# Moving one TensorE turn by half a slot, and the layer norm's pieces by a few places, in a four-stage attention kernel

### What does this kernel compute?

```python
x = x + attn_a(layernorm(x))     # stage 0: causal, with biases
x = x + ffn(layernorm(x))        # stage 1: "split"
x = x + attn_b(layernorm(x))     # stage 2: rotary
x = x + ffn(layernorm(x))        # stage 3: "split" again

def ffn(x):                      # cut
    q, k, v = split(x @ W_qkv)
    sim = mean over heads of cos(q_guide, q), scaled to 0..1
    pos = sim > 0.9              # two classes of tokens
    # each token attends to its own class and to the 5 register tokens;
    # the registers attend once to each class, and take the mean:
    reg_out = (x_pos[:, :5] + x_neg[:, :5]) * 0.5
    return concat(reg_out, tok_out) @ W_proj + b_proj
```

### Which lines change?

`xo` goes from the end of slot 7 to the middle of slot 8. Two statistics pieces and their combination (`T`) go one or two places ahead: the third from (7, 0) to (6, 3), the fourth from (7, 1) to (7, 0), the combination from (7, 2) to (7, 1). The normalised tiles go from (8, 1), (8, 2), (8, 3), (9, 0) to (8, 0) to (8, 3). A pair is (slot, maximum after which the piece runs).

```diff
 TURNS_LATER = {
...
     6: ([("sh", 0, 2)], [("out", -1, 1)]),
-    7: ([("og", 0, 0)], [("xo", 0, 0)]),
+    7: ([("og", 0, 0)], []),
+    8: ([("xo", 0, 0)], []),
     9: ([("nx", -1, 0)], [("nx", -1, 1)]),
...
-NXT_STATS_AT = {(6, 0): 0, (6, 2): 1, (7, 0): 2, (7, 1): 3, (7, 2): T}
-NXT_NORMALISE_AT = {(8, 1): 0, (8, 2): 1, (8, 3): 2, (9, 0): 3}
+NXT_STATS_AT = {(6, 0): 0, (6, 2): 1, (6, 3): 2, (7, 0): 3, (7, 1): T}
+NXT_NORMALISE_AT = {(8, t): t for t in range(T)}
```

### What does the profiler show before the change?

The page is one execution under the profiler, slowest core; times in us unless marked ns, Lnnn a source line. Parts: engine busy times, 40 slices in busy tenths (PEclk is TensorE's granted clock), DMA queues, the critical chain, the costliest instruction groups (busy, mean ns, idle before and its releaser), DMA issues.

```text
span 4587.8 us, 70665 instructions
## 1 busy us (share of the span) xinstructions
PE 4295.0 (94%) x26116; PEld 1911.1 (42%) x26116; DVE 3130.3 (68%) x6572; ACT 2505.1 (55%) x3362; POOL 1657.8 (36%) x922
## 2 busy tenths in 40 slices
PE   5999999999889999999999999999999699999999
PEld 2555555555423433343443333333333233333333
DVE  3655656555376777677777776777766388888886
ACT  2555555555445555555555566566666266666665
POOL 3356565554513443535445243343343300000000
PEclk8999999999989999999999999999999799999999
DMA  5454454544332434343343443443443233333331
GB/s 155 135 174 140 153 163 135 178 142 131 110 96 80 127 99 120 90 124 107 103 123 104 123 129 91 127 120 96 132 113 102 87 85 92 89 94 92 91 93 39
DMA packets 302610, 525.56 MB, mean 115 GB/s; under 512 B 58360, under 2 KB 236476, under 8 KB 285884
## 3 DMA queue, kind: packets, MB, share of 16 engines
q1 hardware_dynamic: 259772, 485.39, 36.6%
q10 hardware_dynamic: 42496, 35.66, 2.4%
HBM read 317.30 MB, written 201.46 MB: 113 GB/s over the span
## 4 chain that ended last, share of the span: by engine, by line
PE 77%; DVE 17%; issue 3%; POOL 1%; DMA 1%; SPq 1%; ACT 1%; DVEq 0%; POOLq 0%
PE o_ps L1266 18%; PE scores L1227 17%; DVE neg_max L898 12%; PE scores_t L1245 11%; PE turn_ps L1298 10%; PE turn_ps L1272 6%; PE turn_ps L1352 5%; PE turn_ps L1305 5%; PE turn_ps L1310 1%; DVE xn L866 1%; PE scores L1230 1%; PE scores_t L1248 1%; PE turn_ps L1316 1%; DVE shift_parts L908 1%; DVE bn L848 1%
## 5 line engine op out<-in xcount | busy, mean ns | idle before, releaser
L898 DVE TENSOR_REDUCE neg_max<-scores 128x1 f32<-128x512 f32 (+3 forms) x4096 | 2454.4, 634 | 1113.2 <-PE scores L1227 679.6
L1096 ACT ACTIVATE probs<-scores_t 128x1024 f32<-128x1024 f32 (+2 forms) x2048 | 1850.9, 943 | 1106.6 <-PE scores_t L1245 870.9
L1227 PE MATMUL scores<-k_stack,q_stack 98*128 98x512 bf16 (+4 forms) x4096 | 1287.5, 369 | 108.1 <-DVE neg_max L898 48.6
L1245 PE MATMUL scores_t<-q_stack,k_stack 100*128 100x512 bf16 (+3 forms) x4096 | 1028.7, 362 | 3.3 <-DMA q_stack<-shift_rows 2.7
L1266 PE MATMUL o_ps<-probs,values 128*32 128x512 f32 (+1 forms) x8192 | 1012.4, 565 | 0.1
L1227 PEld LDWEIGHTS scores<-k_stack,q_stack 96*128 96x128 bf16 (+1 forms) x4096 | 360.4, 97 | 1306.9 <-DVE neg_max L898 993.3
L1245 PEld LDWEIGHTS scores_t<-q_stack,k_stack 100*128 100x128 bf16 x4096 | 393.7, 98 | 447.5 <-issue 119.0
L750 POOL TENSOR_TENSOR parts<-qk_f,parts 128x1024 bf16<-128x1024 f32 x128 | 273.1, 2133 | 487.8 <-ACT parts L1142 464.2
L770 POOL TENSOR_TENSOR sim_inv<-sim_parts,minus_half 128x64 f32<-128x64 f32 x32 | 337.7, 10552 | 197.1 <-DVE sim_parts L979 197.1
L763 POOL TENSOR_TENSOR x_res<-x_res,o_bias_s 128x1024 f32<-128x1024 f32 x32 | 75.6, 2364 | 915.1 <-DMA x_res<-x_after 915.1
L718 POOL TENSOR_SCALAR var_eps<-mean_var 128x4 f32<-128x4 f32 x64 | 14.7, 230 | 963.4 <-DVE mean_var L855 963.4
(11 more groups left out here) (113 smaller groups left out, 4095.1 us busy)
## 6 DMA issues: line engine op xcount, KB each, us to landing
q_stack<-q_parts SPq DMA_DIRECT2D x1536, 64.0 KB, 2.7
values<-v_stage SPq DMA_DIRECT2D x64, 1024.0 KB, 4.0
values<-values SPq DMA_DIRECT2D x64, 1024.0 KB, 6.2
k_parts<-parts SPq DMA_DIRECT2D x192, 256.0 KB, 2.7
q_parts<-parts SPq DMA_DIRECT2D x192, 256.0 KB, 4.4
k_stack<-k_parts SPq DMA_DIRECT2D x256, 192.0 KB, 3.2
k_stack<-k_parts SPq DMA_DIRECT2D x256, 128.0 KB, 3.2
x_after<-x_res ACTq DMA_DIRECT2D x48, 512.0 KB, 2.9
```

The costliest lines, as they stand in the source:

```text
L898: nc.vector.tensor_reduce(neg_max[:, h % G, t:t + 1], bank[:, 0:n], AX.X, ALU.max, negate=True).then_inc(max_done.sem, 1)
L1096: nc.scalar.activation(probs[c][:, h % G, 0:n], st[i][:, 0:n], ACT.Exp).then_inc(exp_done.sem, 1)
L1227: last = nc.tensor.matmul(bank[:, 0:n], q[0:r, h, t * P:(t + 1) * P], k[0:r, h, 0:n], start=True, stop=kind != CAUSAL)
L1245: last = nc.tensor.matmul(st[i][:, off:off + L - q0], k[0:ROWS, h, kt * P:(kt + 1) * P], q[0:ROWS, h, q0:L], start=True, stop=kind != CAUSAL)
```

### How long did it take before?

| what | value |
|---|---|
| time, median of 3 | 4595.83 us (4589.55 to 4609.39) |
| profiled execution: time / span | 4589.67 / 4587.8 us |
| mean granted TensorE clock | 0.979 of full |
| PE busy | 4295.0 us (94%) |
| DVE busy | 3130.3 us (68%) |
| ACT busy | 2505.1 us (55%) |
| POOL busy | 1657.8 us (36%) |
| chain that ended last | PE 77%, DVE 17%, issue 3% |

### What was predicted before the run?

TensorE was taken to set most of a body's end, VectorE the chain from slot 7 to mid slot 9. Gains of 24, 10 and 4 us sum to 38 us: 4595.8 - 38 = 4558 us, range 4533 to 4592 us.

### What happened to the run time?

The kernel now needs 0.54% less time.

The changed kernel takes 4579.95 us (median of 13 runs, 4565.65 to 4585.84), the kernel before beside it 4600.52 us. The ratio is 0.9946 with a 95% interval of 0.9929 to 0.9963, that is 25 us less (0.0054 x 4600; 17 to 33 us by the interval). The profiled execution took 4569.84 us.

The account below looks back on a forecast made before the run.

Parts of the forecast that it names:

- The stretch from slot 7 to the middle of slot 9 runs through VectorE, and behind it VectorE catches up.: Slots 7 to mid 9: little matrix work, VectorE sets the chain until `nx`; wide projections behind it let VectorE catch up.
- `nx` can start at most 0.93 us earlier: Before `nx`: one maximum (0.60 us) leaves, one statistics piece (0.33 us) goes to slot 6, at most 0.93 us gained.
- `nx` waited 49 times, 1.20 us each, in 46 bodies.: At `nx`: TensorE idle 49 times for the fourth normalised tile, 1.20 us each; 46 bodies in stages 0 to 2.
- 0.8 us in each body of stages 0 and 2, 24 us.: Stages 0 and 2, 15 bodies each without `xo`: 0.8 us less per body, 24 us together.
- 0.6 us in each body of stage 1, 10 us.: Stage 1, 16 bodies: slot 7 shorter, slot 8 holding all normalising and taking `xo`; 0.6 us less each, 10 us.
- The wait of `xo` for the scaled output, 0.47 us, goes, and half of it is gained in stage 3, 4 us.: `xo` at its old place, 32 bodies: its 0.47 us wait for og's scaled output goes; half counted in stage 3, 4 us.
- the way to a slower time that the prediction had described: `xo` in slot 8 delays output sums and score tiles; 32 bodies lose 35 us, near 4620 us; chance of slower 0.07.

Follow-up runs that it names:

- the quiet ones: Kernel before and changed kernel, each without the third bf16 part of rotary queries and keys and with the queries' preparation held until slot 14's shift: 4542.94 and 4510.19 us.

### Why was the prediction near in sum, and where its steps missed?

The prediction was 4558 us, 38 us less, in a range of 4533 to 4592 us. The kernel took 4579.95 us, 25 us less by the ratio of 0.9946 (17 to 33). The main cause of the outcome is the one that was named: before, TensorE's turn `nx`, which transposes the normalised tiles of the layer norm, stood idle for the fourth tile in 46 bodies, 33.9 us in all, and after the change none of these waits is left. With only the layer norm's pieces moved the kernel took 36 us less than before (ratio 0.9922, interval 0.9891 to 0.9953). With only `xo`, the registers' output product, moved it took 21 us more.

Point by point:

- *The stretch from slot 7 to the middle of slot 9 runs through VectorE, and behind it VectorE catches up.* Right. No slot after slot 9 got longer in an undisturbed body: slot 10 takes 4.64 us in stages 1 and 2 before and after.
- *`nx` can start at most 0.93 us earlier (one maximum of 0.60 us, one statistics piece of 0.33 us).* Too low as a bound. In stage 2 a body is 1.24 us shorter. The first normalised tile now runs while TensorE does the output sums of slot 8, where VectorE had been idle for 0.28 us in stage 2. So between the third maximum of slot 8 and `nx` VectorE has two tiles in place of three, and a tile (0.32 us) is saved as well: 0.33 + 0.60 + 0.32 us. The statistics piece that goes ahead costs nothing at its new place: in stage 2 it fills an idle time of VectorE of 0.39 us. That VectorE has such gaps there had been taken from rows that do not show that time; the trace bears it out.
- *`nx` waited 49 times, 1.20 us each, in 46 bodies.* The mean hid three sizes. It mixed one wait of 14.3 us at the start of the launch and two of 5.4 us at ends of stages, which the change does not touch, with 15 waits of 0.50 us in stage 0 and 31 of 0.85 us in stages 1 and 2.
- *0.8 us in each body of stages 0 and 2, 24 us.* The sum came out (5.6 + 19.8 = 25 us), but by luck: the term of stage 0 was twice too large and that of stage 2 too small by a third. In stage 0 a body gains 0.37 us, as the maximum that moved there is a causal one, which takes 0.28 us and not 0.68, and the wait there was 0.50 us and not 0.85.
- *0.6 us in each body of stage 1, 10 us.* Right for undisturbed bodies (0.68 us, 10 us in 15 bodies).
- *The wait of `xo` for the scaled output, 0.47 us, goes, and half of it is gained in stage 3, 4 us.* Wrong: nothing is gained. The 0.47 us was idle time of TensorE's weight loads, not of its matmuls, which had 0.14 us of idle time before `xo` in stage 1 and none on record in stage 3. Slots 7 and 8 of stage 3 took 4.38 + 2.86 = 7.24 us and take 3.27 + 3.96 = 7.23 us. While TensorE did `xo` in slot 7, VectorE finished the maxima; without it slot 8 starts sooner and TensorE's second score tile waits for a maximum there. With `xo` alone moved the kernel was 21 us slower (ratio 1.0046, interval 1.0028 to 1.0065), with 0.57 us more in an undisturbed body of stage 1. That is, in stage 1 alone, the way to a slower time that the prediction had described. With the layer norm's new places beside it, an undisturbed body shows no such loss (70.67 us without the move, 70.62 us with it). But slot 8 of stage 1 starts 1.3 us sooner, and TensorE then waits there for the DMA of the shift: 5.1 us in stage 1, against 0.4 us with the layer norm's pieces moved alone and 0.2 us before.
- *What the sum left out.* It took everything else in a body as fixed. It is not: in slot 14 of stage 1 VectorE's conversion of 16 columns runs into a GpSimd instruction, TensorE idles 1.5 us, and in 4 bodies before and 6 after the clock halves for 3.4 us and the next body is hit again. What stage 1 holds above undisturbed bodies came to 27.6 us before and 42.0 us after in the profiled executions, of which 4 us after are in slots 7 and 8. With GpSimd kept out of the way in both kernels the change was worth 33 to 34 us and not 25, and neither kernel had a halved clock in these bodies.

The failed steps are thus the 4 us for the lost wait of `xo`, which was no wait of the matmuls, and the silent assumption that the rest of the body stays as it was. The first put 4 us too much into the gain, and the traces show it. The second is worth about 9 us (34 - 25), and this size is only weakly shown: the two gains are 17 to 33 us and 31 to 38 us by their intervals. The kernel before was itself 10 us apart by the means of the two sets of runs (4601.7 and 4611.8 us), and the changed kernel was not run again beside the quiet ones.

Open: why the number of halved clocks changes with the kernel. The profiled executions had 8 such stretches in the last 15 bodies of stage 1 before, 11 after, 8 with only the layer norm's pieces moved and 20 with only `xo` moved, while TensorE's idle time of slot 14 is the same in all of them. One profile each doesn't settle whether the change causes more of them.

### What carries over to other kernels?

Read a wait per place and not as a mean over a kernel: three long waits outside the bodies made 46 waits of 0.50 and 0.85 us look like 1.20, and stages with other shapes gained 0.37 and 1.24 us from one edit. Look whose idle time a wait is: the 0.47 us before `xo` were of the weight loads, and the matmuls beside them had nearly none to give back. A wait that a moved product no longer has is a gain only if the engine that it waited for is not the one that sets the next slots. Where runs of one kernel spread by 1% (here 43 us), look for a collision that comes and goes; taken out, it was worth 66 us here, more than the change studied.

### What did the runs show of the hardware?

Small VectorE instructions on SBUF waited for a running GpSimd instruction to end: a conversion and a subtraction of 16 columns took up to 2.10 and 2.27 us in place of 0.17. The maxima, which read PSUM, did not: none of the 4096 took more than 0.69 us. The Trainium skill, "SBUF — State Buffer", section "SBUF: two separate sides", says of the port pair that the two engines share that "the shared pair is an exclusive lock, not a bandwidth split", held for a whole instruction by whichever starts first, and that VectorE needs it in a 2-port mode or, against a GpSimd instruction that reads SBUF, with two SBUF inputs. The traces agree for both instructions in that they wait to the end: in the rows shown the delays end within 0.05 us of the end of GpSimd's instruction (1709.24 and 1709.22, 1729.01 and 1728.97), and where GpSimd was held back both take 0.17 us in stage 1. In which mode the conversion ran, no trace shows.

TensorE's granted clock fell to half (0.50, that is 1.2 of 2.4 GHz) for 3.4 us behind an idle time of 1.5 us, in 4 of 15 bodies that had the same idle time in slot 14; in the other 11 it stayed at full there. Of the 8 such stretches of the kernel before in these bodies 4 followed that idle time, and 4 the idle time of slot 2 in the next body (2.64 us in the one shown). With both idle times gone there was none.
